# Late rows scattered and fetched choice by choice in a fused attention and mixture-of-experts kernel

**Profile.** One profiled execution on the slowest core, in us unless ns is written; L12 is line 12 of the kernel. 1 busy time (PEld: TensorE's weight loads), 2 busy tenths in 40 slices (PEclk: granted clock), 3 DMA queues, 4 the chain that ended last, 5 costly groups with the idle time before them and its releaser, 6 DMA issues.

```text
span 1139.4 us, 25547 instructions
## 1 busy us (share of the span) xinstructions
PE 1092.5 (96%) x9548; PEld 718.3 (63%) x9548; DVE 818.5 (72%) x1767; ACT 676.0 (59%) x1892; POOL 481.0 (42%) x541
## 2 busy tenths in 40 slices
PE   7999999999999999999998998899999999999996
PEld 4455655655655655655655566566776768585865
DVE  6766596596596686587577688797786868687755
ACT  5677486486477477477376475547474564727361
POOL 2243254354354355255245265445344352534342
PEclk9999999999999999999999999999999999999999
DMA  9753000100100000000300004374446363534000
GB/s 334 144 170 118 20 1 20 38 2 25 34 1 29 29 2 30 28 1 29 88 12 34 20 11 129 105 147 78 110 92 156 69 144 105 121 107 83 22 20 10
DMA packets 109715, 77.46 MB, mean 68 GB/s; under 512 B 72842, under 2 KB 100634, under 8 KB 109340
## 3 DMA queue, kind: packets, MB, share of 16 engines
q1 hardware_dynamic: 98844, 54.32, 19.7%
q0 software_dynamic: 10752, 21.54, 6.5%
HBM read 49.99 MB, written 33.78 MB: 74 GB/s over the span
## 4 chain that ended last, share of the span: by engine, by line
PE 85%; DVE 5%; ACT 3%; POOL 2%; issue 2%; DMA 1%; SPq 1%; DVEq 0%; POOLq 0%; ACTq 0%
PE up L1614 16%; PE down L1640 16%; PE gen L556 15%; PE score L593 7%; PE gen L570 7%; PE gen L647 6%; PE pt L604 6%; PE pv L624 6%; PE pv L631 4%; ACT prob L864 1%; SPq L1539 1%; POOL slot_inputs L1399 1%; ACT h L832 1%; DMA slot_inputs<-hT,send 0%; ACT h2T L898 0%
## 5 line engine op out<-in xcount | busy, mean ns | idle before, releaser
L1389 POOL TENSOR_SCALAR_AFFINE_SELECT probT_split<-probT 128x512 f32<-128x512 f32 x128 | 99.1, 774 | 304.1 <-ACT probT L872 300.3
L1666 ACT ACTIVATE hid<-up,b1T 128x512 f16<-128x512 f32 (+1 forms) x192 | 122.2, 636 | 175.5 <-PE up L1614 171.4
L1614 PE MATMUL up<-xT,w 128*128 128x512 f16 (+1 forms) x1152 | 210.6, 343 | 5.9 <-DVE xT L1523 3.5
L1640 PE MATMUL down<-w,hid 128*128 128x256 f16 x1920 | 213.7, 273 | 2.3 <-DVE hid L1682 1.3
L1640 PEld LDWEIGHTS down<-w,hid 128*128 128x128 f16 x1920 | 187.1, 98 | 27.8 <-DVE hid L1682 2.7
L556 PE MATMUL gen<-hT,big 128*128 128x512 f16 x768 | 186.5, 382 | 7.4 <-ACT h2T L898 4.3
L864 ACT ACTIVATE prob<-score,negmax 128x128 f32<-128x128 f32 x512 | 180.6, 374 | 0.7 <-DVE negmax L1050 0.7
L1614 PEld LDWEIGHTS up<-xT,w 128*128 128x128 f16 x1152 | 112.5, 98 | 99.0 <-DVE xT L1523 3.6
L1762 POOL DMA_INDIRECT out<-y,tail x80 | 85.9, 1074 | 187.4 <-DVE y L1712 174.2
L1682 DVE TENSOR_TENSOR hid<-hid 128x512 f16<-128x512 f32 (+1 forms) x192 | 112.2, 604 | 55.7 <-ACT hid L1667 55.6
L872 ACT ACTIVATE probT<-pt 128x512 f32<-128x512 f32 x128 | 76.9, 600 | 91.7 <-PE pt L604 91.7
(11 more groups left out here) (163 smaller groups left out, 1533.9 us busy)
## 6 DMA issues: line engine op xcount, KB each, us to landing
slot_inputs<-empty_row SPq DMA_DIRECT2D x80, 129.5 KB, 2.5
raw<-slot_inputs SPq DMA_DIRECT2D x28, 320.0 KB, 5.7
big<-in_L_ffn_W SPq DMA_DIRECT2D x28, 256.0 KB
big<-in_L_ffn_W SPq DMA_DIRECT2D x7, 1024.0 KB
out<-x SPq DMA_DIRECT2D x7, 512.0 KB, 2.9
x<-in_L_attn_x SPq DMA_DIRECT2D x1, 3072.0 KB, 23.3
kept<-out,tail POOLq DMA_INDIRECT x80, 3.4
out<-y,tail POOLq DMA_INDIRECT x80, 2.5
```

The costliest lines, as they stand in the source:

```text
L1389: pool.affine_select(out=probT_split[:, h % 2, :, 1], in_=probT[:, h % 2], pattern=[[0, TILES], [1, P]], compare_op=ALU.is_ge, fill=zero, ...
L1614: mm = pe.matmul(bank, w1[:, par, kd, a, ft * P:(ft + 1) * P], part_rows(e, n, xT[:, par, b * KD + kd, :]), start=(i == 0), stop=(i == 5))
L1640: mm = pe.matmul(down[bank][:, s, :], hid[:, ft, a, t * P:(t + 1) * P], w2[:, par, ft, b, :], start=(i == 0), stop=(i == 3 * FT - 1))
L1666: act.activation(part_rows(e, n, hid[:, ft, 0, :]), bank, ACT.Relu, scale=1 / W_SCALE, bias=bias).then_inc(hid_hi, 1)
```

**Starting point.**

| | before |
|---|---|
| median of 3 runs | 1144.18 us (1142.86 to 1144.82) |
| profiled execution | 1141.23 us, span 1139.4 us |
| PE (TensorE matmul) busy | 1092.5 us, 96% |
| DVE (VectorE) busy | 818.5 us, 72% |
| ACT (ScalarE) busy | 676.0 us, 59% |
| POOL (GpSimd) busy | 481.0 us, 42% |
| mean DMA rate | 68 GB/s |

**Computes.**

```python
for c in range(K):                       # K = 2 choices
    idx, prb = topk_idx[:, c], topk_prob[:, c]
    oh = one_hot(idx, E)
    pos = take_along_axis(cumsum(oh, 0) - 1, idx[:, None], 1)[:, 0]
    keep = pos < CAP
    buf_idx = where(keep, idx * CAP + pos, n_slots)
    xbuf = zeros((n_slots, Dm)).at[buf_idx].set(x, mode='drop')
    xb = xbuf.reshape(E, CAP, Dm)
    hmid = relu(einsum('ecd,edf->ecf', xb, W1) + b1[:, None, :])
    yb = einsum('ecf,efd->ecd', hmid, W2) + b2[:, None, :]
    y = y + yb.reshape(n_slots, Dm)[clip(buf_idx)] * (prb * keep)[:, None]
x = x + gb * y
```

**Patch.** The four scatters of each late round go out by choice (both tiles of choice 0, then both of choice 1) and count on semaphores of their own; each half of a part's loads waits for its own choice's two scatters. GpSimd gathers the first pair's kept rows after the second part's rows have been loaded instead of before. On VectorE two weight splits move from before the low halves of the second part to behind them, and the second and third `finish` move back.

```diff
                                  "r_h2", "r_pack_hi", "r_pack"))
             r_soft, r_exp, r_count, r_lift, r_send, sent = (
                 sem(n) for n in ("r_soft", "r_exp", "r_count", "r_lift", "r_send", "sent"))
+            late_sent = [[sem(f"late_sent{n}_{m}") for m in range(K)] for n in range(2)]
             late_full, late_free = sem("late_full"), sem("late_free")
             late_out = score[1][:].rearrange("p t n -> p (t n)")[:, 512:1024]
 
...
                         route_top(NC + 1)
                         lift_base(NC + 1)
                         route_slots(NC + 1)
-                        for i in range(2):
-                            split_low(dve, 1, 1, i)
                         for k_ in range(FT, 2 * FT):
                             hidden_low(dve, 0, k_)
                         dve.wait_ge(b2_loaded, 16)
                         first_batches(dve, 0)
                         finish(dve, 0, 0, 0)
+                        split_low(dve, 1, 1, 0)
                         turn_first_part(dve, 2)
-                        for i in range(2, 4):
+                        for i in range(1, 4):
                             split_low(dve, 1, 1, i)
                         first_batches(dve, 1)
-                        finish(dve, 0, 0, 1)
                         for k_ in range(2 * FT, UG):
                             hidden_low(dve, 0, k_)
                             if k_ == 2 * FT + 3:
-                                finish(dve, 0, 0, 2)
+                                finish(dve, 0, 0, 1)
+                        finish(dve, 0, 0, 2)
                         turn_part(dve, 1, 1, 0)
                         first_batches(dve, 2)
                         finish(dve, 0, 0, 3)
...
                             pool.indirect_dma_start(
                                 out=xbuf, out_offset=bass.IndirectOffsetOnAxis(ap=send[:, t0 + s, m:m + 1], axis=0),
                                 in_=rows_out[:, t0 + s, :].bitcast(U16), in_offset=None, bounds_check=limit, oob_is_err=False)\
-                                .then_inc(sent, 16)
+                                .then_inc(sent if r < NC else late_sent[r - NC][m], 16)
 
                     def chunk(c, first, last):
                         at = route_at(c)
...
                     chunk(NC - 1, False, True)
                     for m in range(K):
                         pool.wait_ge(raw_first[0][m], 16 * GROUPS)
-                    scatter(NC, range(2 * K))
+                    scatter(NC, (0, 2, 1, 3))
                     reciprocal_std(pool, meanvar[1], rstd[1], r_mv, r_var, r_rstd, NC + 1, slice(2, 4))
                     registers["last_token"] = pool.to_reg(T - 1)
+                    for m in range(K):
+                        pool.wait_ge(raw_first[1][m], 16 * GROUPS)
                     pool.wait_ge(w_lo, 4)
                     pool.wait_ge(x2_sent, 16 * (NC + 1))
                     pool.wait_ge(rows_first[0], 32)
                     read_kept(pool, 0, 0, 0)
-                    for m in range(K):
-                        pool.wait_ge(raw_first[1][m], 16 * GROUPS)
-                    scatter(NC + 1, range(2 * K))
+                    scatter(NC + 1, (0, 2, 1, 3))
                     pool.wait_ge(rows_first[1], 32)
                     for g in range(1, 3):
                         read_kept(pool, 0, g, 0)
...
 
                 lo, hi = FIRST_PARTS[n]
                 for m in range(K):
+                    if n > 0:
+                        sp.wait_ge(late_sent[n - 1][m], 32)
                     for g in range(GROUPS):
                         sp.dma_start(raw[32 * g:32 * g + 32, 0, first_blocks(n, m)].bitcast(U16),
                                      xbuf[first_slots(n, m), g * P:(g + 1) * P].rearrange("(b r) n -> r b n", r=32))\
...
                     sp.wait_ge(x2_ready, 2 * NC)
                     sp.dma_start(out_rows.rearrange("(c t p) d -> c p t d", p=P, t=TILES)[LAST][:, 2:4], x[:, LAST * TILES + 2:NT, :])\
                       .then_inc(x2_sent, 16)
-                    sp.wait_ge(sent, 16 * K * (TILES * LAST + 2))
                     sp.wait_ge(pv_done, H * NC)
                     load_first_part(sp, 1)
                     for m in range(K):
                         sp.wait_ge(raw_first[1][m], 16 * GROUPS)
                     sp.dma_start(b2B[:], b2_in.partition_broadcast(P)).then_inc(b2_loaded, 16)
-                    sp.wait_ge(sent, 16 * TILES * K * NC)
                     load_first_part(sp, 2)
                     sp.wait_ge(rows_turned, len(NPART))
                     load_rows(1, 1)
```

**Estimate beforehand.** TensorE, busy for 96% of the span, was taken to set the end, its three gaps bounding the gain at 4.8 us. The terms 2.4 + 1.3 - 0.2 = 3.5 us gave 1140.7 us, range 1139.2 to 1142.8.

**After the run.** The kernel needs nearly the same time, 0.29% less.

| | median | runs |
|---|---|---|
| before | 1143.46 us | 1142.79 to 1144.82, 6 runs |
| after | 1139.57 us | 1138.94 to 1140.25, 6 runs |

The ratio is 0.9971, with a 95% interval from 0.9961 to 0.9981: the kernel is faster by 3.9 us by the medians, and by 2.2 to 4.5 us by the interval. So the profiles are read here for their waits and for distances between two points, and the times for their sum.

A forecast was written before the change was run, and what follows sets the result against it.

The forecast's parts named there:

- its term: Before expert 0's second part's up products: choice 0's loads run during choice 1's scatters, rows turned about 2.4 us earlier.
- the order's term: Down products behind the second part: two weight splits no longer precede the low halves, gaps of 1.3 us nearly vanish.
- The 0.2 us taken off: Loss of 0.2 us for finishes that now end close to the down product that needs their bank.
- The prediction's way to no gain: Loads slow choice 1's scatters, third finish holds the last down product: some 3 us return, near 1143.7 us; within 0.2% 0.20.
- The third part's rows: They move forward with the second part's, are fetched by choice, and should stay hidden behind the down products; no size.
- The kept rows: Gathered later, they are needed only by the first finish, some 10 us on; no term in the sum.
- Half clock as the cause of the gain: Experiments' rival: half clock behind the gap slows the second part's up products by 1.5 us or more; no chance given.

**Why the prediction was nearly right in its sum and not in its parts.**

The forecast was 1140.7 us, 3.5 us less than the 1144.18 us known then, of which 2.4 us for rows turned (transposed) earlier, 1.3 us for VectorE's order and 0.2 us off. Measured were 1139.57 us, inside its range, and a gain of 3.9 us; 0.7 us of the 1.1 us between the two times is the start, since before took 1143.46 us by six runs. That the sum came so near is partly luck: the fetch brought more than its term, and the order's term is not in the profiles.

- **The main cause is the early fetch.** TensorE had to wait 3.52 us for the second part of expert 0 (the rows of the first late round), because eight loads began only when all four scatters of the round had landed. With scatters and loads by choice alone, and nothing else changed, the kernel took 1140.65 us against 1143.79 (ratio 0.9963, 0.9951 to 0.9975); with the full change but all four scatters waited for before the first load, 1142.36 against 1142.88 (0.9995, 0.9984 to 1.0005), so that almost nothing of the gain is left. All four kernels that fetch by choice were faster beyond their intervals, and neither of the two changed kernels that don't was. The profiles agree: from VectorE's scatter addresses to the turned rows it is 15.5 to 16.3 us in the four that wait for all scatters, 13.0 to 13.5 us in three that fetch by choice and 15.1 us in the fourth, which gathers the kept rows early in the full change. From the first part's up products to the third's TensorE took 37.98 and 39.42 us in the two profiles of before, 35.59 us after and 35.66 us with the fetch alone; behind that, all eight profiles need 396.0 to 396.4 us to the end.
- **Its term was too small.** The prediction let choice 0's loads hide behind choice 1's scatters, put that at 2.4 us, though half of the 5.35 us of load issues that it started from is 2.7 us, and left a wait of 1.1 us. Its mechanism held: the loads started 0.6 us after the last scatter was issued and not 3.06. But the rows were turned 13.5 us after their addresses instead of 16.3, 2.8 us earlier, and alone the fetch measured 3.1 us by the medians. That no wait at all was left in the profile after is in part chance, for TensorE came later as well: the first part's up products ran partly at half clock (a granted clock of 0.50), 7.07 us instead of 5.40. Had they taken 5.40 us, TensorE would have come up to 1.7 us sooner, at about 717.7, and have waited up to 1.1 us for the rows turned at 718.76 (an estimate from these rows). In the full change with VectorE's old order, where they took 5.40 us, the down products behind them were held up for 0.58 us, and again no wait was left.
- **The landing that the fetch no longer waits out.** In the chain of waits of before it is 3.04 us from the last scatter's issue to its landing, 0.97 us of which GpSimd was busy; in the three other profiles that wait for all four scatters it is 2.3 us. The Trainium skill, DMA: Bandwidth & Descriptors, section Anatomy of one DMA, gives a DMA from GpSimd a fixed cost of about 2.0 us, most of it for its completion; these rows agree in kind. The Trainium skill, on the same page under Rules for kernel authors, has a reader of another DMA's data wait for that DMA's semaphore before it is issued. The change keeps to that: each load waits for the two scatters that it needs instead of four.
- **The step that failed is the trace's sum for VectorE's order**: that the two gaps of 0.65 and 0.66 us in the down products behind the second part would vanish and that TensorE would be 1.3 us earlier. They vanished, in all four profiles with the new order. But in each of these the next down product, which ran without a break in the four with the old order, had gaps of 0.8 to 1.5 us in sum with nothing waited for. The stretch from the second part's up products to the third's took 22.98 to 22.99 us in the three profiles with the old order and full clock, and 22.67, 22.80 and 23.57 us in the three with the new order and full clock: no profile shows 1.3 us. Without the early fetch the order had little room, too: in the first profile of before the third part's rows were turned at 742.88, only 0.4 us before TensorE began its up products. The times are not sharp enough: the order alone measured 1.5 us less (interval of the ratio 0.9981 to 1.0001), the full change with VectorE's old order lost 1.0 to 1.4 us, and the full change beside the fetch alone, from which it differs by the order and the kept rows' place, has 0.8 us more gain by the medians and 0.9 us less by the ratios. So what the order is worth stays open; nothing and the predicted 1.3 us both lie inside the interval of the order alone.
- **The 0.2 us taken off** for finishes close to the down product that needs their bank did come. The third part's first down product needs the second `finish`: with the new order it began 0.06 us after that `finish` ended (752.71 against 752.65 in the profile after), and 10.53 to 10.54 us after the third part's up products began, against 10.36 us in all four profiles with the old order. Its weight load is marked as waiting 0.50 us for VectorE, and one later, where the third `finish` ends, 0.19 us. At the next expert's up products 0.1 us of this or less is left. The prediction's way to no gain, a third `finish` that holds up the last down product by much, thus did not come about. Nor is it shown that the loads slowed choice 1's scatters: GpSimd issued these in 0.98 us each, as before (0.97), and the first load of choice 1 began 3.2 us after the last of them was issued, where the landing before took 3.04 us. The third part's rows stayed hidden, as predicted: turned at 739.80, 2.4 us before they were needed.
- **The kept rows** did not show in the prediction's sum. With their gather put back early the full change had the ratio 0.9970 against 0.9971; in its profile the rows' second half came 2.21 us late. One profile does not settle that.
- **Half clock as the cause of the gain** is not needed. The kernels that gained did not run at a higher clock: the mean granted clock of all timed runs was 0.9952 after and 0.9948 with the fetch alone, against 0.9956 and 0.9960 in the two sets of runs of before. Where such a stretch falls may still matter for a part: one behind the wait cost 1.7 us in one profile of before, while the fetch alone removes the wait and gains 3.1 us though its own profile pays for half clock in the first part, and the single profile of before without such a stretch around expert 0 has the longest wait, 3.52 us.

**What to carry to other kernels.**

When one queue writes rows and another fetches them, give each piece of the fetch the semaphore of just the writes that it reads, and order the writes so that the first piece is complete first: the fetch of the first piece then hides behind the landing of the last write. Price a wait by when the waiting engine gets there too, since what slows that engine eats the wait first. And a gap that disappears from a busy engine is gained only when the end of the stretch moves: compare the distance between two fixed points behind it, not the list of gaps.

**What the runs showed of the hardware that was not expected.**

TensorE's clock fell to half in a short stretch of expert 0 in six of eight profiles, each time behind a short wait (2.38 us in four, 2.20 and 1.90 us in the two others). After, behind 2.38 us in which TensorE stood idle until 706.58 (columns as above):

```profile
706.00:708.00 2.00, 1.42 (x8) 1.07 (x9) 1.74 (x3) 0.00 (x0) 1.62 (x2) 0.67 1.05 331
708.00:710.00 2.00, 2.00 (x11) 1.44 (x10) 0.43 (x1) 1.59 (x4) 1.60 (x2) 0.50 0.51 170
710.00:712.00 2.00, 2.00 (x20) 1.75 (x19) 1.74 (x6) 1.68 (x6) 1.27 (x2) 0.97 0.18 47
```

A granted clock of 0.50 is the lower of the two levels, 1.2 instead of 2.4 GHz, and the first part's 48 up products took 7.07 us instead of 5.40. The Trainium skill, TensorE: Matmul & The Clock Gate, section What's actually happening, has the array at 1.2 GHz after idleness and at 2.4 GHz after sustained work; the rows above agree. Yet the same 2.38 us stood before the first part in all eight profiles and were followed by full clock in four of them (5.40 us for the 48 products), and so were the 3.52 us in the first profile of before, so a wait of this length starts such a stretch in some executions and not in others. Where it falls decides its cost: in the first part a wait for rows behind it hides some of the loss, and in the full change with all four scatters waited for, 1.31 us of wait were left; ahead of the second part's up products all 1.7 us count (5.74 instead of 4.06 us for 18 products).

The gaps of 0.8 to 1.5 us in the down product with VectorE's new order, in which TensorE waited for no engine that the profile names, have no cause that these runs show. In all four profiles they lie in the product's second half, behind at least 25 of its 48 matmuls, where the program waits for no semaphore.
